# Sixteen token tiles of shifted-key attention on one core: order of ScalarE's and TensorE's work at both ends, and the first weight load on a second queue

## The edit

The first half of WK is loaded from ScalarE's queue and no longer from SyncE's, and 13 dummy matmuls replace 14. In step 1 ScalarE weighs heads 4 to 13 of its share of tile 0 between the copies of the two key halves of tile 3, not behind both. In step 2 TensorE makes the keys of tile 5 behind the last query piece of tile 3. Tile 14 gets a PSUM bank of its own, and the seeds of tiles 14 and 15 are written at the end of step 15. In step 16 ScalarE takes the alphas and the high parts of tile 14 before it weighs tile 15; VectorE takes tile 14's low parts between its two multiplications of tile 15; TensorE projects both halves of tile 14 before it turns tile 15.

```diff
--- before.py
+++ after.py
@@ -23,7 +23,7 @@
     CENTRE = 1
     RING = 4
     HALF = 512
-    CLEARS = 14
+    CLEARS = 13
     SCALE = float(D) ** -0.5
     SA = B * H
     GROUP = 4
@@ -161,7 +161,7 @@
         a_const = at_ps[1][:, AT + KC * SA:AT + (KC + 1) * SA]
 
         def out_bank(t):
-            return q_ps[0] if t == NT - 1 else out_ps
+            return {NT - 1: q_ps[0], NT - 2: q_ps[1]}.get(t, out_ps)
 
         def scores_of(t):
             base = SCORE + (t // TB) * H
@@ -194,8 +194,7 @@
                 sp.dma_start(x_raw[:, g % 2, :, :], x_groups[:, g * GROUP:(g + 1) * GROUP, :]).then_inc(s_x[g % 2], 16)
 
             sp.dma_start(xt_raw[:, 0, 0, :, :], xt_pieces[:, 0, :, :]).then_inc(s_xt0, 16)
-            for c in range(KC):
-                sp.dma_start(wk_raw[:, c, :], wk[c * P:(c + 1) * P, :]).then_inc(s_wk[c], 16)
+            sp.dma_start(wk_raw[:, 1, :], wk[P:2 * P, :]).then_inc(s_wk[1], 16)
             for c in range(KC):
                 sp.dma_start(wq_raw[:, c, :], wq[c * P:(c + 1) * P, :]).then_inc(s_wq[c], 16)
             sp.dma_start(bias[:, 0:E], row(bq).broadcast_to([P, E])).then_inc(s_bq, 16)
@@ -322,6 +321,7 @@
 
         @block.scalar
         def _(act):
+            act.dma_start(wk_raw[:, 0, :], wk[0:P, :]).then_inc(s_wk[0], 16)
             act.dma_start(col[:, :], cols).then_inc(s_col, 16)
             act.dma_start(nbk_row[:, :], row(bk)).then_inc(s_bkrow, 16)
             act.dma_start(bo_row[BO:BO + 1, :], row(bo)).then_inc(s_bo, 16)
@@ -376,7 +376,7 @@
                 if t == 0:
                     act.wait_ge(s_msb, 2 * B)
                     act.wait_ge(s_mlo, B)
-                if t == NT - 1:
+                if t >= NT - 2:
                     act.wait_ge(s_qk, NQ * NT)
                 else:
                     after(act, s_y, t)
@@ -464,14 +464,14 @@
                     if i == 1:
                         act.wait_ge(s_abias, 1)
                     seed_q(i, 2)
+                if 0 <= i - 2 < NT - 1:
+                    keep_alpha(i - 2)
                 if i == NT:
                     high_stack(NT - 1)
-                if 0 <= i - 2 < NT - 1:
-                    keep_alpha(i - 2)
                 if i > 2 and i + 2 < NT:
                     keep_key(i + 2, 1)
-                weigh(i - 1, 0, 4)
                 if i < NT:
+                    weigh(i - 1, 0, 4)
                     high_stack(i - 1)
                 if i + 1 < NT:
                     seed_q(i + 1, 0)
@@ -483,18 +483,21 @@
                 if i <= 2:
                     high_wo(i - 1)
                     keep_key(i + 2, 0)
+                    if i == 1:
+                        weigh(0, 4, ACT_HEADS)
                     keep_key(i + 2, 1)
-                weigh(i - 1, 4, 8)
+                if i == NT:
+                    weigh(i - 1, 0, 4)
+                elif i != 1:
+                    weigh(i - 1, 4, 8)
                 if 0 <= i - 3 < NT:
                     t = i - 3
                     act.wait_ge(s_p2, t + 1)
                     if t >= 2:
                         act.wait_ge(s_out[t % 2], 16 * (t // 2))
                     act.activation(y[:, t % 2, :], out_bank(t)[:, 0:C], ACT.Copy).then_inc(s_y, 1)
-                if i == NT:
-                    seed_out(NT - 2)
-                    seed_out(NT - 1)
-                weigh(i - 1, 8, ACT_HEADS)
+                if i != 1:
+                    weigh(i - 1, 8, ACT_HEADS)
                 if i % GROUP == 0 and 2 <= i // GROUP + 1 < NG:
                     high_x(i // GROUP + 1)
                 if i == 2:
@@ -507,6 +510,9 @@
                                            ACT.Copy).then_inc(s_msb, 1)
                 if 0 <= i - 2 < NT - 2:
                     seed_out(i - 2)
+                if i == NT - 1:
+                    seed_out(NT - 2)
+                    seed_out(NT - 1)
                 if i + 1 < NT:
                     seed_q(i + 1, 1)
                 if i < NT and i != 2:
@@ -648,6 +654,9 @@
                            for v, slot in ((weighted, t % 2), (keys, t % RING)))
                 a = alpha[:, t % 2, S0:S0 + 2 * H].rearrange("p (s h) -> p s h", h=H)[:, :, heads]
                 dve.tensor_tensor(now, of, a.unsqueeze(3).broadcast_to([P, 2, H // 2, D]), ALU.mult).then_inc(s_lastw, 1)
+                if n == 0:
+                    low(NT - 2, 0)
+                    low(NT - 2, 1)
             for n in range(2):
                 now = weighted[:, t % 2, :, n * HALF:(n + 1) * HALF]
                 dve.wait_ge(s_lastw, n + 1)
@@ -655,9 +664,6 @@
                 dve.wait_ge(s_last01, n + 1)
                 dve.wait_ge(s_lastatt, (n + 1) * H // 2)
                 dve.tensor_tensor(now[:, 0, :], now[:, 0, :], now[:, 2, :], ALU.add).then_inc(s_lastsum, 1)
-                if n == 0:
-                    low(NT - 2, 0)
-                    low(NT - 2, 1)
             low(NT - 1, 0)
             low(NT - 1, 1)
 
@@ -857,7 +863,7 @@
                     project(i - 3, 1)
                 if i + 1 < NT:
                     query(i + 1, 0)
-                if i > 1 and i + 3 < NT:
+                if i > 2 and i + 3 < NT:
                     key(i + 3)
                 if 1 <= i - 2 < NT - 2:
                     project(i - 2, 0)
@@ -865,13 +871,15 @@
                     turn_alpha(i - 1)
                 if i + 1 < NT:
                     query(i + 1, 1)
-
-
+                if i == 2:
+                    key(5)
+
+
+            project(NT - 2, 0)
+            project(NT - 2, 1)
             turn(NT - 1, 0)
             turn_alpha(NT - 1)
-            project(NT - 2, 0)
             turn(NT - 1, 1)
-            project(NT - 2, 1)
             project(NT - 1, 0)
             project(NT - 1, 1)
 
```

## What the kernel has to compute

```python
# x: (2, 1024, 256), cond: (2, 256); 16 heads of 64; W*: 256 x 1024, WO: 1024 x 256
q = (x @ WQ + bQ);  k = (x @ WK + bK);  ak = cond @ WK + bK;  av = cond @ WV + bV
k_shift = stack([pad(k)[t : L + t] for t in range(3)])       # the token before, the token, the token after
K = concat([ak, k_shift]);  V = concat([av, k_shift])        # 4 entries for each token and head
alpha = softmax(einsum("blhd,blhjd->blhj", q, K) / sqrt(64))
att = einsum("blhj,blhjd->blhd", alpha, V)
return x + att @ WO + bO
```

## Where the time went without the edit

| | |
|---|---|
| time, median (lowest) | 196.48 us (196.2) |
| the profiled execution, time and span | 197.57 us, span 195.4 us |
| mean granted TensorE clock | 0.982 |
| busy: PE, DVE, POOL, ACT | 182.3 (93%), 162.5 (83%), 147.6 (76%), 140.1 (72%) us |
| chain that ended last | PE 77%, DVE 13%, ACT 5% of the span |
| PE waited for seeds of the projection (ACT L383) | 4.7 us in 3 waits, longest 2.3 |
| PE waited for seeds of queries (ACT L351) | 1.6 us in 2 waits |
| POOL waited for ScalarE's weighed heads (L367) | 7.3 us in 8 waits, longest 3.1 |

### One profiled run, no edit

The page is one execution under the profiler, slowest core; times in us unless marked ns, Lnnn a source line. Parts: engine busy times, 40 slices in busy tenths (PEclk is TensorE's granted clock), DMA queues, the critical chain, the costliest instruction groups (busy, mean ns, idle before and its releaser), DMA issues.

```text
span 195.4 us, 3595 instructions
## 1 busy us (share of the span) xinstructions
PE 182.3 (93%) x1145; PEld 165.5 (85%) x1145; DVE 162.5 (83%) x209; ACT 140.1 (72%) x440; POOL 147.6 (76%) x79
## 2 busy tenths in 40 slices
PE   7999999889999999999999999999999979696694
PEld 5799588778799999999999999999998968585684
DVE  0743988679849699999898999999999899999940
ACT  3764337557797698959696989687878887684950
POOL 2912009799983989999999999998999999998100
PEclk9999999978999999999999999999999999997999
DMA  5998867870648065614771707074708080000001
GB/s 159 422 412 225 263 245 231 307 216 3 180 143 238 5 187 164 198 47 140 207 213 38 215 28 223 24 215 134 220 28 239 2 241 3 27 2 27 30 0 54
DMA packets 11270, 29.09 MB, mean 149 GB/s; under 512 B 2706, under 2 KB 4755, under 8 KB 11124
## 3 DMA queue, kind: packets, MB, share of 16 engines
q1 hardware_dynamic: 10788, 27.81, 46.3%
q10 hardware_dynamic: 464, 1.06, 1.9%
HBM read 9.99 MB, written 2.10 MB: 62 GB/s over the span
## 4 chain that ended last, share of the span: by engine, by line
PE 77%; DVE 13%; ACT 5%; issue 2%; POOL 0%; ACTq 0%; DVEq 0%; POOLq 0%
PE bank L667 20%; PE bank L669 19%; PE bank L668 19%; PE bank L802 6%; DVE bank L589 5%; DVE qk L546 4%; PE bank L831 3%; ACT weighted L367 3%; PE bank L734 3%; DVE at_lo L552 2%; PE bank L758 2%; PE bank L784 2%; PE bank L825 1%; DVE inv L611 1%; ACT bank L351 1%
## 5 line engine op out<-in xcount | busy, mean ns | idle before, releaser
L306 POOL TENSOR_TENSOR weighted<-keys,alpha 128x2176 f32<-128x2176 f32 x15 | 59.5, 3969 | 13.7 <-DVE alpha L617 13.7
L546 DVE TENSOR_TENSOR qk<-bank,keys 128x1152 f32<-128x1152 f32 (+1 forms) x45 | 52.9, 1219 | 7.0 <-PE bank L669 5.8
L367 ACT ACTIVATE weighted<-keys,alpha 128x64 f32<-128x64 f32 x226 | 58.6, 339 | 0.0
L589 DVE TENSOR_REDUCE bank<-qk 128x48 f32<-128x3072 f32 x16 | 53.6, 3352 | 0.1
L667 PE MATMUL bank<-wo_hi,at_hi 128*128 128x256 f32 x128 | 37.9, 296 | 4.7 <-ACT bank L383 4.7
L319 POOL TENSOR_TENSOR weighted<-weighted 128x1024 f32<-128x1024 f32 x15 | 36.0, 2399 | 7.9 <-ACT weighted L367 7.3
L668 PE MATMUL bank<-wo_hi,at_lo 128*128 128x256 f32 x128 | 36.2, 283 | 0.0
L669 PE MATMUL bank<-wo_lo,at_hi 128*128 128x256 f32 x128 | 36.1, 282 | 0.0
L310 POOL TENSOR_TENSOR weighted<-weighted 128x1024 f32<-128x1024 f32 x15 | 36.1, 2404 | 0.0
L667 PE MATMUL bank<-wq_hi,xt_hi 128*128 128x384 f32 (+3 forms) x98 | 33.3, 340 | 1.7 <-ACT bank L351 1.6
L669 PE MATMUL bank<-wq_lo,xt_hi 128*128 128x384 f32 (+3 forms) x98 | 31.8, 325 | 0.0
(11 more groups left out here) (89 smaller groups left out, 280.4 us busy)
## 6 DMA issues: line engine op xcount, KB each, us to landing
keys<-keys SPq DMA_DIRECT2D x30, 448.0 KB, 4.3
x_raw<-in_x SPq DMA_DIRECT2D x4, 512.0 KB, 4.8
out<-y SPq DMA_DIRECT2D x16, 128.0 KB, 2.4
keys<-keys SPq DMA_DIRECT2D x30, 60.0 KB, 4.2
xt_raw<-in_xt SPq DMA_DIRECT2D x3, 512.0 KB, 5.7
keys<-in_wqt SPq DMA_DIRECT2D x1, 1028.0 KB, 9.6
weighted<-in_wk SPq DMA_DIRECT2D x2, 512.0 KB, 5.0
weighted<-in_wq SPq DMA_DIRECT2D x2, 512.0 KB, 6.6
```

Of the source, the lines that this page charges most:

```text
L306: pool.tensor_tensor(now.rearrange("p (h d) -> p h d", d=D), of.rearrange("p (h d) -> p h d", d=D), a, ALU.mult).then_inc(s_wm, 1)
L367: ins = act.activation(weighted[:, t % 2, 2, c0:c0 + D], keys[:, t % RING, 2, c0:c0 + D], ACT.Copy, scale=alpha[:, t % 2, S0 + k:S0 + k + 1])
L546: dve.tensor_tensor(qk[:, :, c0:c1], q, keys[:, t % RING, :, c0:c1], ALU.mult).then_inc(s_qk, 1)
L589: dve.tensor_reduce(s[:, 1:, :], qk[:, :, :].rearrange("p s (h d) -> p s h d", d=D), AX_X, ALU.add).then_inc(s_score, 1)
```

## A guess before measuring

The prediction took TensorE to bound the filled middle, with waits running through VectorE after about 155 us. Gains of 0.4 + 1.6 + 0.6 + 1.4 = 4.0 us took 196.5 to 192.5 us, range 190.4 to 195.0.

## Timing with the edit

The edit saved 0.63% of the run time.

The changed kernel takes 195.33 us (median of 20 runs, lowest 194.81) against 196.94 us (lowest 195.95) for the kernel before in the same rounds. The ratio is 0.9937 with a 95% interval of 0.9914 to 0.9961. On 196.94 us that is 1.2 us, where 4.0 were forecast, and 195.33 lies above the range. The profiled execution of the changed kernel took 197.30 us, span 195.2 us at a mean granted clock of 0.983; nine of its executions, at 0.999 to 1.0, took 194.81 to 195.06 us, with a span of 192.7 to 192.9. The ratios and intervals here leave out executions over 1.5% above the fastest of their kernel; the medians count all. For the kernel before, seven executions at a granted clock of 1.0, run later beside the experiments, had spans of 194.0 to 194.8 us, median 194.4. At equal clock the change is thus worth about 1.6 us.

The account below looks back on a forecast made before the run.

Parts of the forecast that it names:

- moving tile 5's keys: Step 2: making these keys later lets VectorE run ahead, but TensorE's work stays the same; counted as 0.
- The ten heads of tile 0: Step 1: weighing them in ScalarE's idle gap gives TensorE 1.45 us and VectorE about 2.2 us back; counted as 1.6 us.
- the second of these two terms: Behind step 1's wait: eight transposes taking 1.91 us at a lower clock speed up with less idle time ahead; 0.6 us.
- The start-up: Kernel start: one dummy matmul less, and first weights landing about as much earlier from a second queue; 0.4 us.
- The filled middle: Pipeline's middle: TensorE is busy all of a 20 us stretch, so only starting it earlier or shortening the end wins.
- The end: Last steps: tile 14's high parts first, its projection filling time while tile 15 is still being weighed; 1.4 us.
- The way to a slower kernel: Last two projections and first keys: lower clock costs two to three us, VectorE loses the head's gain; 197.5 us, slower 0.03.

## Looking back

### Why the prediction was wrong

The main cause of the measured outcome: the new place of tile 5's keys in step 2 takes back most of what moving the ten heads wins. It leaves TensorE waiting 2.10 us for the seed of tile 3's second query piece (the bias that ScalarE writes into the PSUM bank ahead of the matmuls), which ScalarE writes only behind five copies of a small matrix made in this step and a residual seed. With those keys put back and the rest of the change kept, the kernel took 193.36 us against 195.33 with the full change, and with the new order kept but the seed written ahead of the copies 193.99 us. Both lie inside the forecast range of 190.4 to 195.0. In the traces the step 2 order costs 1.7 us where the clock holds, and 3.7 us where it falls behind the wait (27.11 and 29.10 us, against 25.40, from the first softmax to tile 1's transposes).

Point by point:

- The step that failed: moving tile 5's keys was put at 0, since "TensorE's work stays the same". It cost 1.7 us of waiting, and 3.7 us with the lower clock. The work did stay the same, but the keys had filled the time until the seed was there. I had asked what the move does for VectorE, and not which seed the query that came forward needs and when ScalarE, with its own list, can write it. The trace of before already had the answer: tile 3's first query piece ended and the keys of tile 5 began at 52.74 us, and the seed of the second piece was written from 54.08 to 54.56. Whatever takes the keys' place there and needs the seed waits about 1.8 us.
- The ten heads of tile 0, weighed in a gap of ScalarE's, were expected to bring 1.6 us, with TensorE's idle time of 1.45 us as the measure, and 0.6 us more because the eight transposes behind that idle time would no longer run at the lower clock. Together that is 2.2 us, and the heads moved alone brought 2.2 us (196.85 to 194.73, ratio 0.9888, 0.9851 to 0.9926). Mechanism and size were right. In that kernel's trace the first softmax is 9.11 us ahead of the second, in place of 11.46, the transposes took 1.09 us and no longer 1.91, and the granted clock stayed at 1.00 from 38 to 60 us.
- In the full change the second of these two terms was lost again in the profiled execution. The transposes took 1.04 us there, but the lower clock came behind the new wait instead and cost 1.5 us. Of three profiled kernels with the new order of step 2 and the late seed two show this fall of the clock, and nine of the twenty executions of the changed kernel, at a mean granted clock of 0.999 to 1.0, were without it.
- The start-up was to win 0.4 us from the second queue and one dummy matmul less. It won nothing that can be measured, and this step failed too: the half of WK on the second queue did not come for nothing. The first token tile is taken at 5.39 us in place of 4.52, now that the weights land beside it and no longer behind it (5.39 to 5.46 us in four traces with the second queue, 4.12 to 4.52 in four without). With the old start-up and tile 5's keys put back the kernel took 193.56 us, with the new one 193.36; the old start-up on the full change gave 195.55 us, with an interval too wide to tell (ratio to before 0.9682 to 1.0018). On this the Trainium skill, "DMA: Bandwidth & Descriptors", section "Issuing engines are not separate DMA queues", says that transfers started by different engines run on the same 16 DMA engines and interleave, so that only issue time is saved. By that rule, the trace agrees: the token tile gave up 0.9 us of landing time (4.52 to 5.39) to the weights on the other queue.
- The filled middle (argued from TensorE's 20.00 busy us in 20 us) was right, and more exactly than I had said: from tile 1's transposes to the last softmax it is 122.79 us in both kernels and 122.79 to 122.81 in the six others that were run. Whatever the head wins or loses arrives at the end unchanged.
- The end was to win 1.4 us and won 1.2 (15.12 to 13.91 us from the last softmax). With the old end put back it was 15.13 us again. Over all traces the new end took 13.88 to 14.34 us and the old one 15.12 to 15.23, so the term stood, a little oversized.
- The way to a slower kernel that I had named, a fall of the clock at both ends, did not come at the places I named, but in the middle of the head, and it did take back part of the gain. Near the end the clock fell in both kernels alike, behind a wait of 2.26 us and ahead of the last two projections.

At equal clock the parts add up: -0.2 to +0.4 for the start-up, -2.0 for the heads (11.46 to 9.42 us between the first two softmaxes), +1.7 for the wait and -1.2 for the end are -1.7 to -1.1 us. The spans at a granted clock of 0.999 to 1.0, 194.0 to 194.8 (median 194.4) before and 192.7 to 192.9 us after, differ by about 1.6.

### What to carry to other kernels

When an entry of one engine's list is moved forward, look up what it needs from every other engine, and where that stands in their lists: the entry it passes may have been what hid a wait. Check this above all in irregular early steps, where one-off copies stand in the list. Where the stretch behind the head keeps its length whatever the head does (122.79 to 122.81 us here), it passes every gain on, so its length between two marks is a quick test of where a change acted. And of a change made of several parts, time each alone: here one part (2.2 us) was worth more than the whole (1.2 us).

### What the hardware showed

- One wait of TensorE's of 2.10 us was followed by about 3.5 us at the lower clock (1.2 GHz in place of 2.4) in the profiled execution. Two more kernels with the same order of step 2 and the same late seed had waits of 1.59 and 1.62 us in this place: the lower clock came behind the first and not behind the second. In the kernel before it came behind a wait of 1.45 us (0.50 of full speed from 42 to 45 us). Behind the wait of 2.26 us near the end the clock fell too: matmuls of 256 columns started 0.21 us apart in place of 0.12. The changed kernel had executions at a mean granted clock of 0.982 (196.7 to 197.3 us) and of 0.999 to 1.0 (194.8 to 195.1 us).
- A one-row operation of GpSimd (1 partition x 1024 elements, 3.41 us) slowed VectorE: a subtraction of 128 x 1024 took 2.06 us beside it, and 1.23 to 1.25 us where the row had begun over 2 us earlier. Where the row began at 6.98 us and not at 7.45, it was the subtraction before, at 7.00 us, that took 2.09 us, and the one at 9.02 us took 1.21, though the row lasted until 9.75. The Trainium skill, "GPSIMD Engine Reference", section "1. Specifications", says that GpSimd shares its SBUF interfaces with VectorE, with contention where VectorE reads two SBUF inputs. The subtraction reads two, and the trace agrees, though no run here moved that one operation alone.
